# Sliding-window attention and FFN on 8 cores: one of five rows of transposed scores is made by a DMA transpose instead of TensorE

**Profile.** The page is one execution under the profiler, slowest core; times in us unless marked ns, Lnnn a source line. Parts: engine busy times, 40 slices in busy tenths (PEclk is TensorE's granted clock), DMA queues, the critical chain, the costliest instruction groups (busy, mean ns, idle before and its releaser), DMA issues.

```text
span 1560.3 us, 40202 instructions; the slowest of 8 cores (1557.3 to 1560.3 us)
## 1 busy us (share of the span) xinstructions
PE 1537.5 (99%) x17576; PEld 934.8 (60%) x17656; DVE 926.9 (59%) x1571; ACT 684.2 (44%) x1002; POOL 393.7 (25%) x570
## 2 busy tenths in 40 slices
PE   7999999999999999999999999999999999999998
PEld 5676877878788888874444444444444444444444
DVE  5678999999999887744553353453452543542323
ACT  4566677777788766662232131231231231221211
POOL 2344555655555667660000000000000000000000
PEclk9999999999999999999999999999999999999999
DMA  9644444544454656778634144233343251332002
GB/s 191 140 114 93 94 100 114 114 100 114 100 121 86 141 93 88 114 153 267 182 108 123 66 135 108 84 119 105 99 126 89 95 149 56 120 95 82 27 16 79
DMA packets 137534, 171.75 MB, mean 110 GB/s; under 512 B 70160, under 2 KB 103184, under 8 KB 135056
## 3 DMA queue, kind: packets, MB, share of 16 engines
q1 hardware_dynamic: 127536, 141.90, 32.4%
q0 software_dynamic: 9824, 27.27, 11.4%
HBM read 126.15 MB, written 58.72 MB: 118 GB/s over the span
## 4 chain that ended last, share of the span: by engine, by line
PE 98%; ACT 1%; DMA 1%; issue 1%; DVE 0%; SPq 0%; ACTq 0%
PE ps L884 27%; PE ps L858 26%; PE ps L840 21%; PE ps L809 8%; PE ps L771 5%; PE ps L759 5%; PE ps L720 4%; PE ps L876 1%; DMA xe_sb<-x 1%; PE ps L827 0%; ACT xnT_sb L1100 0%; DVE neg_sb L969 0%; ACT xn_sb L1095 0%; PE ps L744 0%; PE ps L788 0%
## 5 line engine op out<-in xcount | busy, mean ns | idle before, releaser
L858 PE MATMUL ps<-x2T_sb,w_sb 128*128 128x512 bf16 x1850 | 406.5, 379 | 2.0
L1106 ACT ACTIVATE pT_sb<-ps 128x1024 bf16<-128x1024 f32 x320 | 327.5, 1023 | 169.3 <-PE ps L771 165.4
L1199 POOL TENSOR_TENSOR pT_sb<-pT_sb,masks_sb 128x512 bf16<-128x512 bf16 (+1 forms) x320 | 308.5, 964 | 228.6 <-ACT pT_sb L1106 227.6
L969 DVE TENSOR_REDUCE neg_sb<-ps 128x2 f32<-128x1024 f32 (+2 forms) x256 | 305.8, 1195 | 60.5 <-PE ps L720 57.3
L858 PEld LDWEIGHTS ps<-x2T_sb,w_sb 128*128 128x128 bf16 x1888 | 184.7, 98 | 222.5
L840 PE MATMUL ps<-wv_sb,xnT_sb 64*128 64x512 bf16 x1088 | 278.0, 376 | 0.8 <-ACT qT_sb L1132 0.4
L840 PE MATMUL ps<-xnT_sb,wk_sb 64*128 64x512 bf16 (+1 forms) x1104 | 278.2, 367 | 0.0
L840 PE MATMUL ps<-xnT_sb,wq_sb 64*128 64x512 bf16 (+1 forms) x1104 | 270.6, 354 | 0.0
L884 PE MATMUL ps<-w2a_sb,hb_sb 128*128 128x512 bf16 x970 | 217.8, 379 | 1.2
L809 PE MATMUL ps<-v_sb,pT_sb 64*128 64x65 bf16 x4944 | 201.3, 190 | 0.6 <-issue 0.5
L1030 DVE TENSOR_TENSOR f_sb<-ps,b_sb 128x1024 f32<-128x1024 f32 x31 | 38.0, 1224 | 274.5 <-PE ps L884 274.5
(11 more groups left out here) (108 smaller groups left out, 1680.7 us busy)
## 6 DMA issues: line engine op xcount, KB each, us to landing
x_sb<-x SPq DMA_DIRECT2D x62, 512.0 KB, 4.8
ctx<-cx_sb SPq DMA_DIRECT2D x64, 256.0 KB, 3.0
xo_sb<-x SPq DMA_DIRECT2D x32, 512.0 KB, 4.2
o<-f_sb SPq DMA_DIRECT2D x31, 512.0 KB, 2.9
cl_sb<-ctx SPq DMA_DIRECT2D x28, 512.0 KB, 4.1
x<-x_sb SPq DMA_DIRECT2D x28, 512.0 KB, 5.1
w2b<-w POOLq DMA_DIRECT2D x64, 128.0 KB, 3.2
w_sb<-w POOLq DMA_DIRECT2D x32, 256.0 KB, 5.2
```

Source lines behind the costliest of these rows:

```text
L858: mm = pe.matmul(ps_h[n % 4], w1[:, ci * 1024 + e8 * 128:ci * 1024 + e8 * 128 + 128], x2T[:, e8 * 512:e8 * 512 + 512], start=(e8 == 0), st ...
L969: v.reduce_max(nb[:, 2 * p:2 * p + 2], ps_S.rearrange("p (h k) -> p h k", h=2)[:, :, 0:n], axis=AX, negate=True)._wait_ge(s_S, pair_no(u, ...
L1106: a.activation(pT[u % 2][:, 1024 * p:1024 * p + 1024], ps_T, ACT.Exp)._wait_ge(s_T, pair_no(u, p)).then_inc(s_ex, 1)
L1199: g.tensor_tensor(part, part, mask, op=ALU.mult)._wait_ge(s_ex, pair_no(u, p)).then_inc(s_mk, 1)
```

**Starting point.**

| what | before |
|---|---|
| time, median of 3 (lowest) | 1562.65 us (1561.33) |
| profiled execution | 1561.91 us, span 1560.3 us on the slowest core |
| TensorE busy | 1537.5 us, 99% |
| VectorE, ScalarE, GpSimd busy | 926.9, 684.2, 393.7 us |
| granted TensorE clock, lowest core | 0.999 |
| DMA queue of hardware_dynamic | 32.4% of 16 engines |
| DMA transposes of `xn` into `xnT` (128x1024 bf16, 28) | median 3.6 us, longest 5.4 us to landing |

**Computes.**

```python
x = x + _layernorm(_L0_attn_ref(_layernorm(x), Wq, bq, Wk, bk, Wv, bv))
x = x + _layernorm(_L0_ffn_ref(_layernorm(x), W1, b1, W2, b2))

q = split_heads((hidden_states @ Wq.T + bq) * scale)     # 16 heads of 64
k = split_heads(hidden_states @ Wk.T + bk)
v = split_heads(hidden_states @ Wv.T + bv)
...
scores = jnp.where(valid, q @ k.T, -inf)                 # |i - j| <= 256
ctx = softmax(scores) @ v
...
h = relu(x @ W1 + b1)                                    # 1024 -> 4096
ffn = h @ W2 + b2
```

**Modification.** A unit has 16 of its 20 blocks for each head in T, in 4 steps (`RUNS`, `BLOCKS`). The other four (query tile 3 against key tiles 3 to 6) come from S: its last step is now that row of scores; ScalarE takes its exponential into `pd` with the query's maximum as bias (R), GpSimd masks its first block, and SyncE turns `pd` into the last fifth of `pT` by a DMA transpose, issued in the list ahead of the context store of the unit two back. The two bank pairs alternate by unit: S of unit u uses pair u % 2, T of unit u the other. The products with V of the unit before begin 9 pairs of projection products into a unit (before: 1), for the second head 18 (before: 12). The list is sorted by a time for each item. `masks` grows to 1,024 columns, and `b2` is loaded after the last turned row, since `pd` takes new room in SBUF.

```diff
-PAIR_OF = {3: 0, 4: 1, 2: 2, 7: 2, 0: 3, 5: 3, 1: 4, 6: 4}
-PAIR_TILES = {0: (3,), 1: (4,), 2: (2, 7), 3: (0, 5), 4: (1, 6)}
-MASKED = {0: (384, 512, 0), 1: (0, 128, 128), 2: (256, 512, 0), 3: (0, 256, 0), 4: (128, 384, 0)}
+BLOCKS = (((2, 0), (2, 1), (2, 2), (0, 0)), ((7, 3), (4, 0), (4, 1), (4, 2)), ((1, 0), (1, 1), (5, 1), (5, 2)),
+          ((3, 0), (3, 1), (3, 2), (6, 2)))
+RUNS = ([(2, 0, 3, 0), (0, 0, 1, 3)], [(7, 3, 1, 0), (4, 0, 3, 1)], [(1, 0, 2, 0), (5, 1, 2, 2)], [(3, 0, 3, 0), (6, 2, 1, 3)])
+MASKED = {0: (256, 512, 0), 1: (0, 256, 256), 2: (128, 384, 128), 3: (384, 512, 256)}
+PLACE = {block: (p, i) for p, blocks in enumerate(BLOCKS) for i, block in enumerate(blocks)}
+PLACE.update({(3 + i, 3): (4, i) for i in range(4)})
...
     if n >= STEADY:
-        at_a, at_b = 1, pairs // 2
+        at_a, at_b = 9, 18
...
+def scores_at(u, p):
+    if u <= STEADY:
+        return 5 * u - 8 + p
+    if u == STEADY + 1:
+        return 5 * u - 9 + p + (0.83, 0.67, 0.5, 0.33, 0)[p]
+    return 5 * u - 9 + p + (0.165, 0.33, 0.21, 0.11, 0)[p]
+
+
+def turned_at(u, p):
...
+    return 5 * u + (2.331, 3.211, 4.111, 4.95)[p]
...
+    for u in range(NU):
+        for p in range(5):
+            line += [(scores_at(u, p), 0, ("S", u, p)), (scores_at(u, p) + 0.08, 3, ("M", u, p))]
+        line.append((scores_at(u, 4) + 0.85, 3, ("R", u)))
+        for p in range(4):
+            line += [(turned_at(u, p), 0, ("T", u, p)), (turned_at(u, p) + 0.08, 3, ("X", u, p))]
...
+        line.append((ends["vh", u - 2, 1] + 0.05 if u >= 2 else scores_at(u, 4) + 1.6, 5, ("pd", u)))
...
-    ps_S = ps[:, 0:1024]
-    ps_T = ps[:, 1024:2048]
+    ps_A = [ps[:, 0:1024], ps[:, 1024:2048]]
...
+                if p == 0 and u + 1 < NU:
+                    pe.wait_ge(s_row, u + 2)
+                for i, (_, qi) in enumerate(BLOCKS[p]):
                     for hd in range(2):
                         rows = slice(64 * hd, 64 * hd + 64)
-                        mm = pe.matmul(ps_T[:, 512 * hd + 128 * qi:512 * hd + 128 * qi + 128],
+                        mm = pe.matmul(ps_A[(u + 1) % 2][:, 512 * hd + 128 * i:512 * hd + 128 * i + 128],
                                        sel[rows, 128 * qi:128 * qi + 128], mT[u % 2][rows, :],
-                                       start=(qi == 0), stop=False)
+                                       start=(i == 0), stop=False)
...
                 if hd == 0:
                     hold(s_jv, max(emptied[("v", t, j // 4)][1] for t in range(max(FIRST, 4 * g), 4 * g + 8)))
+                    pe.wait_ge(s_pd[u % 2], 16 * (u // 2 + 1))
...
+            elif kind == "R":
+                u = it[1]
+                if u >= 2:
+                    a.wait_ge(s_pd[u % 2], 16 * (u // 2))
+                for hd in range(2):
+                    half = slice(512 * hd, 512 * hd + 512)
+                    at = 24 * (u % 2) + 22 + hd
+                    row = a.activation(pd[u % 2][:, half], ps_A[u % 2][:, half], ACT.Exp,
+                                       bias=neg[:, at:at + 1])._wait_ge(s_neg, u + 1)
+                row.then_inc(s_row, 1)
...
+            elif kind == "pd":
+                u = it[1]
+                if u >= 2:
+                    sp.wait_ge(s_PV, 2 * (u - 1))
+                sp.dma_start_transpose(pT[u % 2][:, 4096:5120].rearrange("p (c t) -> p c t", c=8), pd[u % 2][:])._wait_ge(
+                    s_rm, u + 1).then_inc(s_pd[u % 2], 16)
```

More of the change, by code:

```diff
@@ L109, in prelude @@
             order += [("l1", t + 1), ("rs", t + 1 - FIRST)]
-    order += [("pt", 7, 0), ("pt", 7, 1), ("pf", FULL[0], 1), ("tr", 7)]
+    order += [("pt", 7, 0), ("pt", 7, 1), ("pf", FULL[0], 1)]
     order.append(("ev", FULL[0]))
@@ L216, in fill @@
 def fill():
-    where, ends = {}, {}
+    timed, ends = [], {}
     k0 = 0
@@ L228, in fill @@
                 if item:
-                    timed.append((at, lane, item))
+                    timed.append((s0 + min(slots - 0.01, at * slots / total), lane, item))
+                    if item[0] in ("h", "mh") or item[0] == "vh" and item[3:] == (3, 7):
+                        ends[item[:3] if item[0] == "vh" else item[:2]] = timed[-1][0]
                 at += cost
[L231 to L236, removed]
+    return timed, ends
+def scores_at(u, p):
[5 more added lines that the diff above has]
+def turned_at(u, p):
+    if u == NU - 1:
+        return 5 * u + (1.6, 2.5, 3.4, 4.3)[p]
+    if u < STEADY - 1:
+        return 5 * u + (2.7, 3.6, 4.5, 5.4)[p]
+    if u == STEADY - 1:
+        return 5 * u + (2.5, 3.4, 4.3, 5.15)[p]
+    return 5 * u + (2.331, 3.211, 4.111, 4.95)[p]
 CAST_FIRST = (0, 2, 1, 3, 4, 6, 7, 5)
@@ L249, in slot_order @@
     first, last = -8, 5 * NU
[L250 to L260, removed]
+    timed, ends = fill()
+    extra = {s: [] for s in range(first, last + 2)}
+    line = [(at, 1 + lane, item) for at, lane, item in timed]
+    for u in range(NU):
[4 more added lines that the diff above has]
+            line += [(turned_at(u, p), 0, ("T", u, p)), (turned_at(u, p) + 0.08, 3, ("X", u, p))]
+        line.append(((ends["vh", u - 2, 0] + 0.15) if u >= 2 else ends["mh", u] + 0.1, 4, ("mc", u)))
+        if u < NU - 1:
+            for hd in range(2):
+                line.append((ends["vh", u, hd] + 0.1, 4, ("cx", u, hd)))
+        line.append((ends["vh", u - 2, 1] + 0.05 if u >= 2 else scores_at(u, 4) + 1.6, 5, ("pd", u)))
+    line.append((-2.3, 6, ("tr", 7)))
+    for k, name in enumerate(STREAM[:-3]):
+        line.append((ends["h", k] + 0.1, 5, ("ev", name)))
     def batch(s, t):
@@ L317, in slot_order @@
         extra[s].append(("w2l", piece))
[L318 to L346, removed]
+    for s in range(first, last + 2):
+        line += [(s + 0.5, 6, item) for item in extra[s]]
+    order = [item for _, _, item in sorted(line, key=lambda x: x[:2])]
     tail = [("h", i // 8, i % 8, 0) for i in range(8 * len(STREAM) - 8 - LAG, 8 * len(STREAM) - 8)]
@@ L429, in build_program @@
     ident = place("ident_sb", [128, 128], BF16)
-    masks = place("masks_sb", [128, 512], BF16)
+    masks = place("masks_sb", [128, 1024], BF16)
     bk = place("bk_sb", [128, 8], F32)
@@ L434, in build_program @@
     b1 = place("b1_sb", [128, 32], F32)
+    pd = [place(f"pd_sb{i}", [128, E], BF16, top + 2048 * i) for i in range(2)]
     b2 = place("b2_sb", [128, E], F32)
@@ L543, in build_program @@
     s_T = sem("scoresT_filled")
+    s_row = sem("row_exp_done")
+    s_rm = sem("row_masked")
+    s_pd = [sem(f"row_turned{i}") for i in range(2)]
     s_ex = sem("exp_done")
@@ L625, in pair_no, with turned_no @@
         return 5 * u + p + 1
+    def turned_no(u, p):
+        return 4 * u + p + 1
     def prep_no(s, k):
@@ L709, in tensor_program @@
                                                                          ("q", g + 1, j))))
-                if p < 4:
-                    skip = first_key(g, p) - p
-                    work = [(4 * g + p, run) for run in ring_runs(4 * g + p + skip, 4 - skip)]
+                    if u >= 3:
+                        pe.wait_ge(s_ex, turned_no(u - 3, 3))
+                if p > 0:
+                    skip = first_key(g, p - 1) - (p - 1)
+                    work = [(4 * g + p - 1, run) for run in ring_runs(4 * g + p - 1 + skip, 4 - skip)]
                 else:
@@ L723, in tensor_program @@
                                        start=True, stop=True)
-                        if first and pair_no(u, p) > 1:
+                        if first and p > 0:
                             mm._wait_ge(s_mx, pair_no(u, p) - 1)
@@ L755, in tensor_program @@
                 hold(s_mc, u + 1)
-                for qi in range(4):
+                if p == 0 and u + 1 < NU:
+                    pe.wait_ge(s_row, u + 2)
+                for i, (_, qi) in enumerate(BLOCKS[p]):
                     for hd in range(2):
                         rows = slice(64 * hd, 64 * hd + 64)
-                        mm = pe.matmul(ps_T[:, 512 * hd + 128 * qi:512 * hd + 128 * qi + 128],
+                        mm = pe.matmul(ps_A[(u + 1) % 2][:, 512 * hd + 128 * i:512 * hd + 128 * i + 128],
                                        sel[rows, 128 * qi:128 * qi + 128], mT[u % 2][rows, :],
-                                       start=(qi == 0), stop=False)
[L762 to L766, removed]
+                                       start=(i == 0), stop=False)
+                        if i == 0 and hd == 0 and (p > 0 or u + 1 == NU):
+                            mm._wait_ge(s_ex, turned_no(u, p) - 1 if p > 0 else turned_no(u - 2, 3))
+                runs = [run for run in RUNS[p] if 4 * g + run[0] >= FIRST]
+                for t, a, m, i in runs:
                     ks = (j * RING + (4 * g + t) % RING) * 128
@@ L770, in tensor_program @@
                         rows = slice(64 * hd, 64 * hd + 64)
-                        mm = pe.matmul(ps_T[:, 512 * hd + 128 * a:512 * hd + 128 * (b + 1)],
```

(56 more changed lines are left out.)

12 lines of the change are left out of this document (4 added, 8 removed).

**After the run.** Change in run time: +1.4%.

The changed kernel takes 1584.73 us (median; 1581.92 to 1585.98), the kernel before 1562.09 us on the same chip. The ratio is 1.0141, with a 95% interval of 1.0125 to 1.0157: by these medians it is slower by 22.6 us. The profiled executions took 1561.9 us before and 1581.9 us after, so what the traces have to explain is 20.0 us.

The account below looks back on a forecast made before the run. The prediction took TensorE to bound the kernel where the change acts, busy throughout three stretches between 160 and 580 us. Sum: 1562.7 - 31 (TensorE saving) + 7 (VectorE) + 2 (new waits) = 1541 us, range 1532 to 1556 us.

Parts of the forecast that it names:

- The saving on TensorE, 31 us: A fifth of the maxima products and of the transposed scores leaves TensorE: 15.6 us each, together 31 us, 0.49 us a unit.
- Nothing is added on TensorE: The change only removes work from TensorE, one of five steps of transposed scores in each of 64 units, and adds none.
- VectorE close behind, 7 us lost: From 160 to 440 us a unit would last 9.5 us with VectorE 99% busy; about half of 14 us is lost, 7 us.
- Except for some 2 us of new waits: After 440 us VectorE is less busy, so the gain stays there, less some 2 us of new waits.
- ScalarE and GpSimd have room: ScalarE and GpSimd have room; no time was added for them in the sum.
- The DMA transpose: The transpose by DMA has about a unit of time, and such a transpose lands in 3.6 us.
- The strongest way to end slower: Bank pairs and tight VectorE stall TensorE starting scores or transposed scores, 1.0 us a unit: 1595 us; over 2% slower, 0.04.

**Why the prediction was wrong.**

**The main cause.** The kernel is 22.6 us slower because its new order of work makes TensorE stop for results that came in time before: its stops within attention, counted from the starts of its matmuls, grew from 5.6 to 49.7 us, against 27.3 us of streaming saved. Leaving one of five steps of transposed scores out of the old order gave 1546.6 us, 15.5 us less than the 1562.1 us before. The new order with its alternating bank pairs, four steps, no turned row and the products with V at their old places took 1562.0 us, 15.4 us more. With the products with V 9 and 18 pairs into a unit it took 1576.6 us, another 14.6 us. The row's own work, two exponentials, a mask and a DMA transpose, brought it to 1584.7 us, 8.1 us more. So 30 us of the 38 lost against the 1546.6 us are the order's. With the whole change in place and only the products with V put back the kernel took 1568.3 us; taken in this order the row's work costs 6.3 us and the later place of these products 16.4 us.

**The saving on TensorE, 31 us: right in kind, too large.** It was worked out from two rounded shares of 5%. The columns give 27.3 us (2 x 0.213 us in 64 units), and even in the old order only 15.5 us reached the time. "Nothing is added on TensorE" left out some 4 us: the stretches in which only one half of its rows has a matmul grew from 50.6 to 59.0 us.

**VectorE close behind, 7 us lost: the mechanism was right, the size too small.** The prediction took 7 us for it, from 160 to 440 us, and nothing after. With just one step of transposed scores left out of the old order, TensorE's stops for maxima rose from 0.4 to 10.6 us and all stops from 5.6 to 18.3 us, some 8.6 us of this rise from 160 to 440 us. Taking the maxima over half of the keys in the changed kernel brought it from 1584.7 to 1559.4 us. The prediction treated VectorE as a share of a unit (99%). What counts is its work between two given products. From the last step of scores of one unit to the second of the next the changed order leaves 3.47 us (3.75 before). In them VectorE has to take two maxima of 1.2 us, a minimum, a reciprocal and a scaling, about 3.15 us in both kernels, and with the products ahead of them the second step comes after 3.84 us; over the same 280 us VectorE was idle more than before.

**"Except for some 2 us of new waits": the step that failed.** It took the new order for free. TensorE stops 18.3 us in the old order with four steps and 49.7 us in the changed kernel: 31 us of new waits in place of 2. The later place of the products with V keeps the second head's scaling between the last maximum of a unit and the first of the next, where the new order leaves less time, for 0.37 us of stop in nearly every unit; with the products early it stands ahead of both, and these stops fall from 19.0 to 0.7 us. The later place also removes something: with the products early, TensorE stops 9.5 us for the masks, which falls to 1.5 us with them late. It costs more than that: 1584.7 us for 1568.3. Moving only the scaling behind the first maximum gave 1589.6 us, since the eviction of v then held a bank that projections wait for.

**"ScalarE and GpSimd have room": right as a share, wrong in place.** ScalarE is busy 102 of 140 us, but each step of transposed scores has to wait for the exponential of the step before it, and the fourth comes 1.75 us after the third where the five of before came with the scores, 1.8 to 2.1 us apart. With the products with V early, TensorE stopped 13.8 us for exponentials, for 1.2 us before; with the row's work left out it was still 13.7 us, so this is the order and not the row's two exponentials.

**The DMA transpose: right.** It had the time that the prediction gave it: past the first 60 us the longest landed in 8.1 us, the median of all is 3.9 us, TensorE's stops for the turned row and the masks together are 1.5 us, and with a plain copy in place of the transpose the kernel took 1581.0 us, 3.7 us less, with intervals that overlap.

**The strongest way to end slower is near to what came.** The prediction named it: alternating bank pairs and a tight VectorE that make TensorE wait at each unit's scores or transposed scores. It priced it at 1 us a unit, 1595 us, and gave ending over 2% slower a chance of 0.04. The stops measured are 44 us more than before over 64 units, 0.7 us a unit, against a saving of 0.43 us. The part of the tight VectorE is shown, that of the bank pairs is not.

**What stays open.** Whether the 15.4 us of the new order belong to the shared banks themselves, or only to the places that were chosen, wasn't separated. Some 10 us of the changed kernel's stops have no releaser in the profile; with half maxima some 30 us of stops were left in all. Moving one step of scores earlier gave 1580.7 and 1584.9 us, which tells nothing.

**What to carry to other kernels.**

Where an engine at 99% feeds on results of one at 93%, a saving on the first is worth only what the second's list allows between two given products: lay out the stretch in which results are due, and add up what stands ahead of each, before counting on a share of idle time. A change that removes work and reorders the rest should be timed in two parts, the removal alone first: here it was worth 15.5 us, and the order that came with it cost 30. An in-order engine that falls behind wasn't helped by moving one item within the crowded stretch, as the wait went to the next one (1589.6 us); moving the item out of the stretch, with the products that it follows, was worth 16.4 us.

**What the runs showed of the hardware.**

A single stop of TensorE of 2 to 3 us can cost more than itself. In the changed kernel TensorE starts no matmul between 562.7 and 565.0 us, at a place where the profile names no releaser. Stretches around it (length, busy us by engine, PEclk, DMA share, GB/s):

```profile
562.00:565.00 3.00, 0.87 (x17) 0.62 (x12) 1.08 (x1) 1.60 (x2) 2.80 (x4) 1.00 1.28 98
565.00:567.00 2.00, 1.98 (x43) 1.77 (x45) 0.47 (x1) 0.90 (x1) 0.06 (x1) 0.82 0.49 53
567.00:569.50 2.50, 2.50 (x31) 1.78 (x29) 1.44 (x4) 1.39 (x3) 1.27 (x4) 0.50 0.61 107
569.50:572.00 2.50, 2.50 (x36) 1.61 (x34) 2.41 (x3) 0.15 (x1) 0.50 (x1) 0.96 1.03 201
```

Just after it has started again its granted clock falls to 0.50, that is 1.2 GHz: by the three stretches 0.18 x 2.0 + 0.50 x 2.5 + 0.04 x 2.5 = 1.7 us of its work are lost besides the stop. The kernel before has no such stretch from 60 us to its end, while the changed kernel with each unit's last step of scores moved ahead of the last step of transposed scores had three, behind stops of 2.3 to 3.5 us; yet a stop of 2.4 us at 526.8 us of the changed kernel had none behind it. The Trainium skill ("TensorE: Matmul & The Clock Gate", Part 1) says that idleness takes the clock to 1.2 GHz and activity gives it back; the trace agrees in both levels and in that a stop went ahead, though not every stop of this length was followed by a fall.
